# A selective scan with its B rows loaded through ScalarE's queue, and its duplications issued ahead of the C loads

### Which function is being tuned?

```python
def _mamba(x, in_proj_w, conv_w, conv_b, x_proj_w, dt_proj_w, dt_proj_b, A_log, Dvec, out_proj_w):
    ...
    dbc = xs @ x_proj_w.T
    dt = softplus(dbc[..., :DT_RANK] @ dt_proj_w.T + dt_proj_b)
    Bm = dbc[..., DT_RANK:DT_RANK + D_STATE]      # 16 states
    Cm = dbc[..., DT_RANK + D_STATE:]
    A = -jnp.exp(A_log)
    dA = jnp.exp(dt[..., None] * A)
    dBu = dt[..., None] * Bm[:, :, None, :] * xs[..., None]
    _, hs = associative_scan(combine, (dA, dBu), axis=1)   # h = dA * h + dBu
    y = jnp.einsum('blds,bls->bld', hs, Cm) + xs * Dvec
    y = y * silu(z)
    return y @ out_proj_w.T
```

### What does the change do?

Three things differ. The loads of B are issued by ScalarE after the decays of the step before, one step later in the program than SyncE issued them. In SyncE's loop the third DMA of a duplication comes ahead of the C load of its step, not behind it. And ahead of the scan the C load of step 1 waits until the second chunk's duplication, which ScalarE issues, has landed.

```diff
-            def b_load(img, k):
-                d, _, pr = at_step(k)
-                if k == POOL_FROM:
-                    sp.wait_ge(in_psum, signal(in_psum, img + 1))
-                else:
-                    sp.wait_ge(ub_pool, signal(ub_pool, img, pool_products(k)))
-                for j in range(SPP):
-                    row = SPP * pr + j
-                    sp.dma_start(b_sb[CG * j:CG * j + CG, :], bc_dram[img, d, row:row + 1, :].to_broadcast([CG, N])).then_inc(b_loaded, 16)
...
                 double_second(sp, img, 0)
                 bc_store(img, 1)
+                sp.wait_ge(dup[1], signal(dup[1], img, DUPS))
                 c_load(img, 1)
                 for k in range(STEPS):
-                    if k + 3 < STEPS and pool_makes(k + 3, SPP - 1):
-                        b_load(img, k + 3)
+                    for c in INPUTS_AT.get(k - 1, ()):
+                        double_second(sp, img, c)
                     if k + NC < STEPS:
                         c_load(img, k + NC)
-                    for c in INPUTS_AT.get(k - 1, ()):
-                        double_second(sp, img, c)
                     for c in INPUTS_AT.get(k, ()):
                         double_first(sp, img, c)
...
+            def b_load(img, k):                       # ScalarE's program
+                d, _, pr = at_step(k)
+                if k == POOL_FROM:
+                    act.wait_ge(in_psum, signal(in_psum, img + 1))
+                    act.wait_ge(bc_stored, signal(bc_stored, img, 16 * (d + 1)))
+                else:
+                    act.wait_ge(ub_pool, signal(ub_pool, img, pool_products(k)))
+                for j in range(SPP):
+                    row = SPP * pr + j
+                    act.dma_start(b_sb[CG * j:CG * j + CG, :], bc_dram[img, d, row:row + 1, :].to_broadcast([CG, N])).then_inc(b_loaded, 16)
...
                 if k + 1 < STEPS:
                     decays(img, k + 1)
+                if k + 2 < STEPS and pool_makes(k + 2, SPP - 1):
+                    b_load(img, k + 2)
```

### What did one profiled run look like?

How to read it: one execution, slowest core, us unless ns; L and a number is a source line. 1 busy time by engine, 2 the same in 40 slices (tenths; PEclk the granted TensorE clock), 3 DMA queues, 4 the chain that set the end, 5 groups by cost and what they waited for, 6 DMA issues and landing times. The chain is left out here.

```text
span 821.0 us, 6134 instructions; the slowest of 8 cores (807.4 to 821.0 us)
## 1 busy us (share of the span) xinstructions
PE 581.0 (71%) x1944; PEld 213.4 (26%) x1944; DVE 607.1 (74%) x510; ACT 370.6 (45%) x487; POOL 500.9 (61%) x279
## 2 busy tenths in 40 slices
PE   6866999945575656556699993666655564699998
PEld 2733543311110111111243331111111111144443
DVE  1498425959999889999548477999979999713443
ACT  3423657738654132342365357755223324153432
POOL 1494001208999988988404824999989989636000
PEclk9889999956767577796799975667568787799999
DMA  8000000141632785545003142443486454402221
GB/s 248 3 1 1 1 1 0 32 109 53 141 89 77 161 185 135 129 108 130 24 0 54 51 102 64 116 115 77 106 195 161 127 131 124 91 26 79 90 74 54
DMA packets 28145, 71.12 MB, mean 87 GB/s; under 512 B 4242, under 2 KB 5538, under 8 KB 28114
## 3 DMA queue, kind: packets, MB, share of 16 engines
q1 hardware_dynamic: 27250, 69.17, 33.5%
q10 hardware_dynamic: 864, 1.57, 0.9%
HBM read 56.50 MB, written 1.64 MB: 71 GB/s over the span
## 5 line engine op out<-in xcount | busy, mean ns | idle before, releaser
L1617 POOL TENSOR_TENSOR arena<-arena 128x1024 f32<-128x1024 f32 x126 | 293.7, 2351 | 72.0 <-DVE arena L1401 56.3
L834 PE MATMUL ps<-arena,sum_w 128*64 128x512 f32 x512 | 189.2, 882 | 113.0 <-POOL arena L1617 112.5
L1401 DVE TENSOR_TENSOR_SCAN arena<-arena,ps 128x1024 f32<-128x1024 f32 x110 | 246.3, 2276 | 1.3
L1133 ACT ACTIVATE arena<-arena,a_neg 128x1024 f32<-128x1024 f32 x110 | 121.9, 1139 | 99.2 <-DMA arena<-arena 55.2
L1381 DVE TENSOR_TENSOR ps<-arena,ps 128x1024 f32<-128x1024 f32 x110 | 129.3, 1215 | 13.9 <-DMA arena<-arena 13.9
L808 PE MATMUL ps<-parts,sel_bc 96*64 96x512 bf16 x256 | 52.4, 498 | 81.6 <-DVE ps L1381 81.6
L834 PEld LDWEIGHTS ps<-arena,sum_w 128*64 128x64 f32 x512 | 42.5, 186 | 220.3 <-POOL arena L1617 154.7
L1640 POOL TENSOR_TENSOR arena<-arena,w_head 128x512 f32<-128x512 f32 x32 | 47.1, 1472 | 57.9 <-DMA w_head<-cw_dram 28.7
L1133 ACT ACTIVATE ps<-arena,a_neg 128x1024 f32<-128x1024 f32 x18 | 20.1, 1118 | 134.4 <-DVE arena L1401 134.4
L1168 ACT ACTIVATE arena<-ps,vec 128x512 f32<-128x512 f32 x64 | 43.8, 687 | 77.9 <-PE ps L891 77.9
L903 PE MATMUL ps<-arena,w 128*128 128x512 f32 x128 | 65.7, 604 | 3.7 <-POOL arena L1640 3.7
(11 more groups left out here) (162 smaller groups left out, 765.0 us busy)
## 6 DMA issues: line engine op xcount, KB each, us to landing
arena<-bc_dram SPq DMA_DIRECT2D x128, 256.0 KB, 4.3
arena<-arena SPq DMA_DIRECT2D x42, 256.0 KB, 4.0
x_in<-bc_dram SPq DMA_DIRECT2D x36, 256.0 KB, 4.6
w_head<-cw_dram SPq DMA_DIRECT2D x32, 256.0 KB, 3.2
arena<-arena ACTq DMA_DIRECT2D x6, 256.0 KB, 4.0
x_in<-in_x SPq DMA_DIRECT2D x2, 512.0 KB, 6.8
w<-in_W SPq DMA_DIRECT2D x1, 1024.0 KB
out<-y SPq DMA_DIRECT2D x4, 256.0 KB, 2.9
```

Source lines behind the costliest of these rows:

```text
L834: mm = pe.matmul(ps[CG * i:CG * i + CG, Y_BANK + hf, :], sum_w[:], half(hb[:, unit(k, i) % NHB, :], hf), start=False, stop=(pr == PAIRS_S ...
L1133: act.activation(u_banks(i) if pool_makes(k, i) else da[:, unit(k, i) % NDA, :], dt[d][:, SPP * b + i, :], ACT.Exp, scale=a_neg[:, d, SPP ...
L1401: dve.tensor_tensor_scan(hb[:, n % NHB, :], decay, drive, 0.0, ALU.mult, ALU.add).then_inc(h_scanned, 1)
L1617: pool.tensor_tensor(hb[:, n % NHB, :], hb[:, n % NHB, :], cb[:, k % NC, :], ALU.mult).then_inc(hc_ready, 1)
```

### How long did it take before?

| | before |
|---|---|
| median of 3 runs | 819.16 us (818.02 to 819.67) |
| the profiled execution's own time | 822.78 us |
| its span, slowest core | 821.0 us (cores 807.4 to 821.0) |
| mean granted TensorE clock, slowest core | 0.815 |
| VectorE busy | 607.1 us (74%) |
| TensorE busy | 581.0 us (71%) |
| GpSimd busy | 500.9 us (61%) |
| ScalarE busy | 370.6 us (45%) |
| the SyncE and ScalarE queues' share of the 16 DMA engines | 33.5% |

### Did it help?

New time over old: 0.9928, so faster.

The kernel takes 813.1 us (812.53 to 814.02, 4 runs), where the one before took 819.29 us (818.02 to 819.67, 4 runs) beside it. The medians lie 6.2 us apart; the ratio is 0.9928, with a 95% interval of 0.9911 to 0.9945, or 5.9 us faster. Some executions of these kernels are slower as a whole, with a lower granted clock on a die (one of the old kernel took 861.5 us, with 0.76 to 0.77 on four cores and 0.81 to 0.82 on the others), and the times, ratios and intervals here leave them out.

What follows compares the result with a forecast made beforehand. The prediction took VectorE to set the pace where the change acts, waiting for the last duplication and now and then for GpSimd's product. It summed 819.2 - 5 (scan starts) - 2 (second half) = 812.2 us, between 807.5 and 817.0.

Steps and rivals of the forecast that it cites:

- The size of the gain at the start: VectorE's start of each scan: third DMA lands as fast as the second, starting 3.2 and 1.8 us earlier, 5 us together.
- That it reaches the end: Whole kernel: both images follow each other on the path, so the 5 us from the scan starts reach the end.
- That the held C load comes in time: Step 1 of the scan: the C load is needed only after VectorE's two products and four scans, so it lands in time.
- The gain in the scan's second half: B no longer ahead of C in SyncE's queue: a fifth of VectorE's 11.0 us of waits for GpSimd, 2 us.
- The way to the other side: Steps 15 to 17: SyncE, held by duplications, sends C late; 14.8 us outweigh the gains, 827 us; slower by over 0.2% 0.08.

### Why was the prediction right, and where it was off?

**The main cause.** The kernel is faster because the C load of step 1 no longer runs beside the last DMA of the second chunk's duplication, for which VectorE waits to start each scan. With that one wait added to the old kernel, and nothing else, the ratio was 0.9928 (0.9904 to 0.9952), the same as with the whole change (0.9928, 0.9911 to 0.9945). With everything else and not the wait it was 0.9986 (0.9967 to 1.0005). With the C load issued ahead of the duplications, so that it has landed by then and nothing has to wait, it was 0.9924 (0.9904 to 0.9945). The mean span of the eight cores, which scatters less than the slowest core's time, fell by 4.9 us with the wait alone, by 5.3 us with the early C load and by 1.2 us with everything but the wait.

**The size of the gain at the start.** The forecast was 812.2 us, and 813.1 us was measured. For the start the prediction took it that the third DMA, without the C load, would land as fast as the second one had, in 4.05 us, and expected 3.2 + 1.8 = 5 us from the two scans. Over the eight cores VectorE's gap ahead of the scan fell from 7.2 to 3.7 us and from 6.3 to 4.1 us, 5.8 us together before rounding. On core 3 the third DMA was quicker than its model, 3.1 us from issue to VectorE's start in both scans; the model was a DMA issued right behind another one of the same size.

**That it reaches the end.** The prediction said that the images follow each other on the path. After each start, the scan's first half took 107.8 us before and after, to a tenth, and the mean core's span fell by 6.2 us with 5.8 us from the two gaps. That the total came so near is in part luck: the start gave 0.8 us more than the 5 us forecast, the second half of the scans 0.7 us less than the 2 us forecast, and the stages that the change doesn't touch lost 0.9 us.

**That the held C load comes in time.** GpSimd's multiplication in step 1 waited 1.95 us on core 3, and for VectorE's scan, not for the C row, as before (1.94 us). The prediction named two products and four scans of VectorE ahead of it; in the trace it is four products and three scans.

**The gain in the scan's second half, the step that was off.** The prediction counted 2 us there, a fifth of VectorE's 11.0 us of waits for GpSimd, since B would no longer stand ahead of C in SyncE's queue. The stages show 1.3 us (step 15 to 17: 1.0 and 0.2 us; from there to the scan's end: 0.4 us gained and 0.3 us lost).

Most of those 11.0 us had nothing to do with C rows. In step 15 of each scan VectorE waits 3.8 us for GpSimd's first product, and GpSimd comes to it from its own work without a pause. GpSimd and VectorE before, core 3:

```profile
283.80 2.35 POOL L1617 TENSOR_TENSOR arena<-arena 128x1024 f32<-128x1024 f32 x1
286.10 2.35 POOL L1607 TENSOR_TENSOR arena<-arena,x_in 128x1024 f32<-128x1024 f32 x1
...
288.48 2.29 DVE L1401 TENSOR_TENSOR_SCAN arena<-ps,arena 128x1024 f32<-128x1024 f32 x1 [3.80 <-POOL arena L1607]
```

This wait is 3.8 to 3.9 us on all eight cores, in both scans, before and after. Only the rest could shrink, 3.4 us on core 3 and 2.8 us in the mean; it fell to 1.7 us in the mean.

GpSimd's wait for C rows did not get shorter in sum: over the eight cores it was 9.1 us before and 8.9 us after. The 15.6 us that the prediction quoted were those of one core, the one with the most.

What made the 1.3 us is shown only in part. With B alone moved to ScalarE the slowest core's time was 0.998 of the old kernel's (0.9958 to 1.0002), and the mean span of the cores fell by 1.2 us (± 1.0); with the third DMAs put ahead of the C loads as well, the mean span was the same 815.1 us. So B is the likelier source, and the third DMAs' place gained nothing that these runs can show. In which stage B's microsecond arises is not shown: the old kernel was not profiled beside these runs, and from step 15 to 17 in the first scan old loops on that chip took 15.6 to 15.8 us in the mean, B alone 15.6 us, and both parts together 15.1 us, with one execution of each.

Moving a load to another queue doesn't take its bytes off the DMA engines: on core 3 the whole program moved 71.12 MB before and after, and SyncE's and ScalarE's queues together took 34.4% of the engines' time before (33.5% of it SyncE's) and 34.6% after (29.0% SyncE's). The Trainium skill says so too, in "Trainium Kernel Development and Optimization", section Key Constraints: DMAs issued from several engines run on the same 16 DMA engines and interleave.

**The way to the other side.** The prediction feared that SyncE, held by a duplication's first DMAs, would send the C rows of steps 15 to 17 late, and that this could cost 14.8 us. On core 3 a small part of it happens after: GpSimd has a new wait of 1.60 us for the C row of step 17. But its wait in step 16 fell from 3.62 to 2.45 us, and from step 15 to 17 in the first scan core 3 took 15.3 us where it took 16.4. GpSimd's timeline before, core 3:

```profile
300.22 2.36 POOL L1617 TENSOR_TENSOR arena<-arena 128x1024 f32<-128x1024 f32 x1 [3.62 <-DMA arena<-bc_dram]
...
304.83 6.96 POOL L1617 TENSOR_TENSOR arena<-arena 128x1024 f32<-128x1024 f32 x3
```

And after:

```profile
294.85 2.36 POOL L1619 TENSOR_TENSOR arena<-arena 128x1024 f32<-128x1024 f32 x1 [2.45 <-DMA arena<-bc_dram]
...
303.41 6.96 POOL L1619 TENSOR_TENSOR arena<-arena 128x1024 f32<-128x1024 f32 x3 [1.60 <-DMA arena<-bc_dram]
```

### What carries over to other kernels?

When a stage begins on the landing of a DMA, look at what else is in flight then, on any queue: here 512 KB that were first used some 20 us after their issue cost 5.8 us over two places. Issue the bulk earlier or hold it back until the urgent one has landed; both gave about 0.7%. And read a wait over all cores before counting on it: the slowest core's 15.6 us were 9.1 us in the mean. Of a wait's total, count only what the change can shorten: of VectorE's 11.0 us for GpSimd, 7.6 us were two waits that no load had caused.

### What did the hardware show that was not expected?

The cost of transfers on the other queue did not go by their bytes. From the third DMA's issue on ScalarE's queue to VectorE's start it took 3.1 us with no C load beside it, 5.2 to 7.2 us with 512 KB on SyncE's queue, and 6.7 and 7.4 us with 1,024 KB, each on the slowest core of its kernel. That is about twice the lone time, and little more for twice the bytes.

Why it is so stays open. The Trainium skill, in "DMA: Bandwidth & Descriptors", section Queues, rings and completion order, says that each DMA engine goes round the queues that have work for it, packet by packet. The times above would fit such turns, with the longer queue going on after the shorter has finished. But they would fit service in order of issue as well: on the slowest core with 1,024 KB, only two of the four 256 KB loads were issued ahead of the third DMA in either scan, the same 512 KB as in the kernel before. No run here separates the two.
